# Grouped attention: the row maximum is subtracted by TensorE in PSUM

### What is the reference?

```python
def grouped(q, k, v):            # q: layernorm(x), k = v = ctx_512 (32 x 64 x 64)
    qh = q.reshape(b, s, 8, 4, 8).transpose(0, 2, 3, 1, 4)
    kh = k.reshape(b, s, 8, 8).transpose(0, 2, 1, 3)
    vh = v.reshape(b, s, 8, 8).transpose(0, 2, 1, 3)
    scores = einsum('bkgsd,bktd->bkgst', qh, kh) / sqrt(8)
    attn = softmax(scores, axis=-1)
    return einsum('bkgst,bktd->bkgsd', attn, vh)   # and x = x + this
```

### What was edited?

The negated maximum is stored as two bf16 numbers for each row and head: the rounded value and the rest. TensorE multiplies the bf16 identity by each of them, spread over the 64 keys by a stride of zero, and adds the products to the scores in PSUM: four matmuls of 128 x 512 for each unit, `lower`. VectorE's 128x1024 subtraction is gone; in its place stand two operations on 128x16. ScalarE's exponential now reads PSUM and writes SBUF. TensorE's order becomes turn n, lower n + 1, scores n + 2, mix n, and ScalarE's bring n, exponential n + 1. The second group of score matmuls no longer has `start=True`.

```diff
--- before.py
+++ after.py
@@ -2233,6 +2233,7 @@
         prob = sc.sb("g1_prob", [P, 2, H * S])
         probT = sc.sb("g1_probT", [P, 2, HP, P])
         best = sc.sb("g1_best", [P, 2, H])
+        most = sc.sb("g1_most", [P, 2, 2, H], BF16)
         rec = sc.sb("g1_rec", [P, 2, H])
         mix = sc.sb("g1_mix", [P, 2, D])
         score_ps = sc.ps("g1_score_ps", [P, 2, 2, 512])
@@ -2248,6 +2249,7 @@
         zturned = s("zturned")
         qT_in = s("qT_in")
         done = s("done")
+        lowered = s("lowered")
         halves = [slice(b * S, (b + 1) * S) for b in range(2)]
 
         with nc.Block() as block:
@@ -2299,14 +2301,23 @@
                     t, u = n // 2, n % 2
                     pe.wait_ge(keys, before + 1)
                     pe.wait_ge(qT_in, t + 1)
-                    pe.wait_ge(shifted, before + n + 1)
+                    if n >= 2:
+                        pe.wait_ge(exped, before + n - 1)
                     for g in range(2):
                         for b in range(2):
                             for r in range(2):
                                 rows = slice(b * S + r * 4 * GD, b * S + (r + 1) * 4 * GD)
                                 i = nc.tensor.matmul(score_ps[halves[b], u, r, g * 4 * S:(g + 1) * 4 * S], qT[rows, t % 2, u * 2 + g, :],
-                                                     kbd[rows, t, :, :].rearrange("p h k -> p (h k)"), start=True, stop=True, skip_group_check=True)
+                                                     kbd[rows, t, :, :].rearrange("p h k -> p (h k)"), start=g == 0, stop=True, skip_group_check=True)
                     i.then_inc(scores, 1)
+
+                def lower(n):
+                    pe.wait_ge(shifted, before + n + 3)
+                    for r in range(2):
+                        for part in range(2):
+                            i = nc.tensor.matmul(score_ps[:, n % 2, r, :], K["ident_b"], most[:, n % 2, part, r * KVH:(r + 1) * KVH].unsqueeze(2).broadcast_to([P, KVH, S]),
+                                                 start=False, stop=True, skip_group_check=True)
+                    i.then_inc(lowered, 1)
 
                 def turn(n):
                     pe.wait_ge(exped, before + n + 1)
@@ -2329,9 +2340,12 @@
                 turn_z(1)
                 score(0)
                 score(1)
+                lower(0)
                 pe.wait_ge(framed, 3)
                 for n in range(NU):
                     turn(n)
+                    if n + 1 < NU:
+                        lower(n + 1)
                     if n % 2 and n // 2 + 2 < NT:
                         turn_z(n // 2 + 2)
                     if n + 2 < NU:
@@ -2353,8 +2367,9 @@
                     act.activation(qT[:, t % 2, :, :], turn_ps[:, 0:QG * S].rearrange("p (g t) -> p g t", g=QG), ACT.Copy).then_inc(qT_in, 1)
 
                 def exponent(n):
-                    act.wait_ge(shifted, before + n + 3)
-                    act.activation(prob[:, n % 2, :], prob[:, n % 2, :], ACT.Exp, scale=GD ** -0.5).then_inc(exped, 1)
+                    act.wait_ge(lowered, n + 1)
+                    act.wait_ge(turned, before + n + 1)
+                    act.activation(prob[:, n % 2, :], score_ps[:, n % 2, :, :].rearrange("p c k -> p (c k)"), ACT.Exp, scale=GD ** -0.5).then_inc(exped, 1)
 
                 def bring_probT(n):
                     act.wait_ge(turned, before + n + 3)
@@ -2364,13 +2379,12 @@
                 bring_q(0)
                 bring_q(1)
                 exponent(0)
-                exponent(1)
                 for n in range(NU):
                     bring_probT(n)
+                    if n + 1 < NU:
+                        exponent(n + 1)
                     if n % 2 and n // 2 + 2 < NT:
                         bring_q(n // 2 + 2)
-                    if n + 2 < NU:
-                        exponent(n + 2)
 
             @block.vector
             def _(dve):
@@ -2390,9 +2404,11 @@
                     score = score_ps[:, n % 2, :, :].rearrange("p c (h k) -> p (c h) k", k=S)
                     dve.tensor_reduce(best[:, n % 2, :], score, AX.X, ALU.max)
                     dve.drain()
-                    dve.wait_ge(turned, before + n + 1)
-                    dve.tensor_tensor(prob[:, n % 2, :].rearrange("p (h k) -> p h k", k=S), score,
-                                      best[:, n % 2, :].unsqueeze(2).broadcast_to([P, H, S]), ALU.subtract).then_inc(shifted, 1)
+                    if n >= 2:
+                        dve.wait_ge(lowered, n - 1)
+                    dve.tensor_scalar(most[:, n % 2, 0, :], best[:, n % 2, :], -1.0, None, ALU.mult)
+                    dve.drain()
+                    dve.scalar_tensor_tensor(most[:, n % 2, 1, :], best[:, n % 2, :], -1.0, most[:, n % 2, 0, :], ALU.mult, ALU.subtract).then_inc(shifted, 1)
 
                 def norm(n):
                     t, u = n // 2, n % 2
```

### What does the profiler show before the change?

How to read it: one execution, slowest core, us unless ns; L and a number is a source line. 1 busy time by engine, 2 the same in 40 slices (tenths; PEclk the granted TensorE clock), 3 DMA queues, 4 the chain that set the end, 5 groups by cost and what they waited for, 6 DMA issues and landing times. The chain is left out here.

```text
span 1468.1 us, 28166 instructions
## 1 busy us (share of the span) xinstructions
PE 1196.2 (81%) x10822; PEld 783.6 (53%) x10822; DVE 908.4 (62%) x1771; ACT 576.7 (39%) x1046; POOL 483.7 (33%) x439
## 2 busy tenths in 40 slices
PE   3788876698897788868999999999789788875655
PEld 1556653464664566644666666666455466652323
DVE  3788864524423455536748668666478776666886
ACT  2465654534422466623333324322123444443222
POOL 4766642223322133212232332232266400012332
PEclk9899996899999799969999999999899888886777
DMA  8000000000000122243122211221000000000000
GB/s 245 15 2 2 2 2 0 1 1 0 1 1 1 33 67 67 67 164 106 62 66 70 68 63 65 71 71 58 0 1 0 1 2 2 2 2 1 15 15 29
DMA packets 53987, 52.88 MB, mean 36 GB/s; under 512 B 27550, under 2 KB 39656, under 8 KB 53864
## 3 DMA queue, kind: packets, MB, share of 16 engines
q1 hardware_dynamic: 52728, 51.17, 11.4%
q10 hardware_dynamic: 1136, 0.03, 0.0%
HBM read 48.82 MB, written 2.36 MB: 35 GB/s over the span
## 5 line engine op out<-in xcount | busy, mean ns | idle before, releaser
L1643 POOL TENSOR_TENSOR moe_h_low<-moe_hid,moe_h_high 128x512 f16<-128x512 f32 x96 | 112.0, 1167 | 285.8 <-ACT moe_h_high L1767 285.8
L1762 ACT ACTIVATE moe_sg<-moe_slot_ps 128x512 f32<-128x512 f32 x96 | 57.2, 596 | 230.9 <-PE moe_slot_ps L1669 223.6
L1839 DVE SCALAR_TENSOR_TENSOR moe_tmp<-moe_slot_ps,moe_sg 128x512 f32<-128x512 f32 x96 | 66.2, 689 | 83.4 <-PE moe_slot_ps L1669 81.2
L1669 PE MATMUL moe_slot_ps<-moe_z_high,w_high 128*128 128x512 f16 x384 | 115.6, 383 | 0.0
L1669 PE MATMUL moe_slot_ps<-moe_z_high,w_low 128*128 128x512 f16 x384 | 115.1, 382 | 0.0
L1669 PE MATMUL moe_slot_ps<-moe_z_low,w_high 128*128 128x512 f16 x384 | 114.8, 381 | 0.0
L1677 PE MATMUL moe_out_ps<-w_high,moe_h_high 128*128 128x256 f16 (+1 forms) x384 | 105.2, 274 | 7.0 <-POOL moe_h_low L1643 7.0
L1677 PE MATMUL moe_out_ps<-w_high,moe_h_low 128*128 128x256 f16 (+1 forms) x384 | 105.2, 274 | 0.0
L1677 PE MATMUL moe_out_ps<-w_low,moe_h_high 128*128 128x256 f16 (+1 forms) x384 | 105.2, 274 | 0.0
L344 POOL TENSOR_TENSOR rr<-rr,cst 128x32 f32<-128x32 f32 x16 | 87.3, 5459 | 2.3
L1843 DVE TENSOR_TENSOR moe_hid<-moe_tmp,moe_wide_w 128x512 f32<-128x512 f32 x96 | 69.7, 726 | 24.0 <-issue 15.3
(11 more groups left out here) (347 smaller groups left out, 3072.2 us busy)
## 6 DMA issues: line engine op xcount, KB each, us to landing
moe_wide_w<-moe_shared_weights SPq DMA_DIRECT2D x64, 192.0 KB, 2.7
moe_wide_w<-moe_shared_weights SPq DMA_DIRECT2D x64, 128.0 KB, 2.9
moe_wide_w<-moe_shared_weights SPq DMA_DIRECT2D x64, 64.0 KB, 2.7
x_up_raw<-in_L_ffn_w_dram SPq DMA_DIRECT2D x16, 192.0 KB, 2.9
x_up_raw<-in_L_ffn_v_dram SPq DMA_DIRECT2D x16, 192.0 KB, 3.5
x_down_raw<-in_L_ffn_w_dram SPq DMA_DIRECT2D x8, 384.0 KB, 4.8
X<-in_x_dram SPq DMA_DIRECT2D x4, 512.0 KB, 4.8
mem<-in_L_attn_mem_w_dram SPq DMA_DIRECT2D x2, 1024.0 KB
```

The lines of the kernel that those rows point to most:

```text
L1643: pool.tensor_tensor(h_low[:, k % 2, :], hid[:, k % 2, :], h_high[:, k % 2, :], ALU.subtract).then_inc(lows, 1)
L1669: i = nc.tensor.matmul(slot_ps[:, b, x, :], ws[:, c, x, chunk_at(n)], zs[:, g % 2, c, :], start=k == 0, stop=k == 3 * C - 1)
L1762: act.activation(sg[:, k % 2, :], slot_ps[:, k % 2, 0, :], ACT.Silu, scale=1 / W_SCALE).then_inc(silu, 1)
L1839: dve.scalar_tensor_tensor(tmp[:, b, :], slot_ps[:, b, 1, :], H_SCALE / W_SCALE, sg[:, b, :], ALU.mult, ALU.mult).then_inc(taken, 1)
```

### How fast was the old version?

| what | value |
|---|---|
| median of 3 runs | 1474.27 us (1473.75 to 1480.48) |
| the profiled execution's own time | 1469.92 us |
| its span in the trace | 1468.1 us |
| PE, DVE, ACT, POOL busy over the span | 81%, 62%, 39%, 33% |
| first score matmul of the stage to last transpose of probabilities | 1162.0 to 1313.7 us |
| L2391, maximum, 32 times | 39.0 us busy, 1219 ns each |
| L2394, subtraction, 32 times | 39.2 us busy, 1225 ns each |
| L2402, reciprocal of 128x16, 32 times | 8.0 us busy, 249 ns each |
| L2357, exponential, 32 times | 33.8 us busy, 1057 ns each |

### Did it help?

Faster: a run takes 1.5% less time than it did.

The changed kernel takes 1452.6 us (1451.66 to 1455.32) against 1474.39 us before: a ratio of 0.9846, with a 95% interval of 0.9817 to 0.9875, or 22 us less. Its profiled execution took 1452.23 us, with a span of 1450.4 us.

What follows compares the result with a forecast made beforehand. TensorE was to become the grouped attention's bound: 4.3 to 4.5 us for a unit against 4.7, saving 6 to 12 us over 31 units at the full clock. Taking 9 us gave 1465 us, range 1455 to 1484 us.

Steps and rivals of the forecast that it cites:

- The change takes 1.23 us out of the ring: Grouped attention: VectorE's subtraction of 1.23 us leaves the ring; two small VectorE operations of about 0.25 us each enter it.
- a shorter ring of waits: Grouped attention: a ring over two units, scores through mix and transposes to scores again, sets the pace; no engine is full.
- something that merely fits: ScalarE in grouped attention: the exponential and the bring fit behind other work of TensorE; no gain was given for their order.
- The bound: Grouped attention after the change: TensorE becomes the bound, nearly without gaps, at 4.3 to 4.5 us for a unit.
- The overlap that this rests on: Maximum and small operations (1.9 us) just fit in the gap between scores and `lower`, behind mix and transposes (2.1 us).
- the new unit: One changed unit on TensorE at the full clock: 3.6 us, 3.4 as groups overlap, and with `lower` 4.3 to 4.5 us.
- The old unit: One of the grouped attention's 32 units before the change: 4.7 us each, about 145 us in all.
- The estimate for the products: Four 128x512 two-byte products added to each unit on TensorE: 0.9 to 1.2 us, from two overlapping ones at 0.59 us.
- the gain hang on the full clock: Grouped attention: 0.2 to 0.4 us less per unit, 6 to 12 us, if fuller TensorE gets the full clock mostly.
- The forecast slower side: Clock stays at 0.83: 4.3 us of work becomes 5.1, about 1487 us; chance of slower by over 0.5% was 0.22.

### Why was the prediction right in direction and too small in size?

- **What caused the 22 us.** The main cause is ScalarE's new order. ScalarE brings unit n's turned probabilities from PSUM before it takes the exponential of unit n + 1; it used to take that exponential first, and TensorE waited for the bring (1.57 us every second unit in most of the stage). With that order alone, and the subtraction still on VectorE, the kernel took 1438.6 us against 1473.6 us before, 35 us less. The move of the subtraction costs time. With the products on TensorE and the old order the kernel took 1489.4 us, 16 us more than before. On top of the new order the products make it 14 us slower (1452.6 against 1438.6 us).
- **The same by the stage alone.** The whole time varies by some microseconds in stages that no edit touches, so the stage, from its first statistics to its last addition, is the surer measure: 165.0 us before and 150.0 after, 129.4 with the order alone, 177.9 with the products and the old order. The order is thus worth 35.6 us, and the products cost 12.9 us with the old order and 20.6 with the new one. For a unit the order gives 1.15 us (4.68 to 3.53), and the products take 0.67 of it back (4.20). About 0.44 of the 1.15 is what the full clock gives by itself, as useless matmuls in TensorE's wait had the old kernel at 4.24 us; the other 0.71 is by difference the wait itself.
- **"The change takes 1.23 us out of the ring" was the step that failed.** The prediction ascribed the gain to a shorter ring of waits (scores, maximum, subtraction, exponential, bring, mix, transposes), and took the new order for something that merely fits. The subtraction left the ring, but the four products, `lower`, came in behind the transposes, and two small operations with them, and the removal by itself gained nothing: with the old order a unit took 5.07 us, against 4.68 before. VectorE had room for the subtraction: with the order alone it was busy for 9.0 us in ten, at 3.53 us for a unit. What the diff does to the order of one engine had to be priced by itself, and I did not do it.
- **The bound was right.** TensorE was forecast to run nearly without gaps, and it is busy for 10.00 us of ten. With half of the products left out a unit fell from 4.20 to 3.78 us, so nothing else sets the pace there. The overlap that this rests on, maximum and small operations behind mix and transposes, held narrowly: the second small operation ended 0.11 us before `lower` started. Its terms, 1.22 + 2 x 0.25 us, add to 1.7 and not to the 1.9 that the prediction has; from the end of the scores it took 1.8 us.
- **The term that was mis-sized is the new unit.** The old unit was taken as 4.7 us and measured 4.68. The new one was taken as 4.3 to 4.5 us, with about 4.4 used, and measured 4.20, so the loop gave 14.7 us where I had 9. The estimate for the products, 0.9 to 1.2 us (which on top of 3.4 makes 4.6 and not 4.5), was too high: they start 0.217 us apart, (1.03 - 0.379) / 3 from the duration of a group of four and the 379 ns of one, and so add 4 x 0.217 = 0.87 us. From the start of `lower` to the next group it is 0.96 us, but the transposes before it take 0.93 us from start to start in place of 1.02. The Trainium skill, page "TensorE: Matmul & The Clock Gate", section "Back-to-back issue gap", gives N / 2.4 + 2.5 ns for isolated matmuls, 216 ns for 512 columns; this trace agrees with that formula. The same section gives about 131 ns for 512 columns in a stream of weight loads and matmuls; these four have a weight load each and start 217 ns apart, so the measurement decides against that figure here.
- **The clock behaved as I had hoped.** I made the gain hang on the full clock, and it was granted 1.00 where it had been 0.83. That this is worth something by itself was shown by ten useless matmuls in the old kernel's wait: 1461.2 us against 1473.6, and 4.24 us for a unit. At the same full clock the old ring is thus as quick as the changed stage (4.24 against 4.20 us for a unit, 151.4 against 150.0 us for the stage). The old kernel itself, where it was granted 1.00, took 4.21 us for a unit: (1296.40 - 1287.98) / 2 from the starts of its transposes. So, with the full clock before, the change would have gained next to nothing in its stage. The whole time with the useless matmuls is still 8.6 us above the change's; its trace has 6.1 us of that ahead of the stage and 1.4 behind it, where no line of the kernel differs. The Trainium skill, same page, section "A second HAM failure mode: psum-queue depth-cycling", describes a TensorE that idles briefly and often between groups of matmuls and whose clock swings between its levels. The kernel before agrees, with a wait of 1.57 us in a stretch at 0.83; the change with the old order does not show it, with waits of 1.01 and 0.39 us and 1.00 throughout. The forecast slower side, 1487 us with the clock still at 0.83, did not come; it lay outside the stated range of 1455 to 1484 us, and 4.3 / 0.83 is 5.2 and not 5.1 us.
- **What lay outside my sum.** The last stage took 3.3 us less in the one trace than in the other, but it varied from 146.8 to 150.1 us over six kernels with the same code there, so I ascribe this to no part of the change. The profiled execution of before was itself 4.4 us below the median of its runs and that of after 0.4 below, so the traces show 17.7 us of the 21.8. With the stage's 15.0 us alone the time would have been about 1459 us, inside the range; these few microseconds, which no run ties to a part of the change, took the measured 1452.6 us below its 1455.

### What carries over to other kernels?

When a diff moves work to another engine and also changes the order of some engine's queue, price the two apart; here the order was worth 35 us and the moved work cost 13 to 21 us of its stage. Before an operation is taken off an engine, ask whether that engine or the place of a copy in ScalarE's in-order queue makes TensorE wait, since bringing out what is ready before starting what has just been produced needs no more work, and here it gave 35 us. When a stage is read at a granted clock below 1.00, compare with a stretch of the same stage at 1.00 first: part of the gain from a fuller TensorE can be the clock.

### What did the runs show of the hardware that was not expected?

The busy share of TensorE does not by itself tell the clock. The kernel before, in which it was busy for 8.4 us of ten with a wait of up to 1.57 us every second unit, was granted 0.83 in most windows; the change with ScalarE's old order, with 8.6 us of ten and waits of 1.01 and 0.39 us, was granted 1.00 in all windows of its steady part. The rows of the kernel before in such a low stretch, TensorE's timeline:

```profile
1219.13 1.11 PE L2324 MATMUL g_out_ps<-g_vk,g_probT 128*64 128x18 f32 x32 [1.57 <-ACT g_probT L2362]
...
1221.37 1.12 PE L2294 MATMUL g_turn_ps<-tab,g_z 64*64 64x64 f32 x16
1222.42 1.98 PE L2307 MATMUL g_score_ps<-g_kbd,g_qT 32*64 32x256 f32 x16
1224.33 1.12 PE L2324 MATMUL g_out_ps<-g_vk,g_probT 128*64 128x18 f32 x32
```

The turned queries take 1.12 us there and the scores 1.98 us, against 0.68 and 1.09 us at the full clock, so they run mostly at the lower of the clock's two levels (1.2 and 2.4 GHz). The mix right behind them is at 1.12 us again: the clock falls and recovers within a pair of units, and 0.83 is the mean over both.

The length of the wait before it does not by itself decide whether the clock falls. In the same trace two mixes waited 1.31 and 1.30 us; the transposes behind the first ran at the full clock, and those behind the second did not:

```profile
1238.75 1.11 PE L2324 MATMUL g_out_ps<-g_vk,g_probT 128*64 128x18 f32 x32 [1.31 <-ACT g_probT L2362]
1239.80 1.09 PE L2316 MATMUL g_probT_ps<-tab,g_prob 128*128 128x128 f32 x8
...
1247.17 1.11 PE L2324 MATMUL g_out_ps<-g_vk,g_probT 128*64 128x18 f32 x32 [1.30 <-ACT g_probT L2362]
1248.21 1.95 PE L2316 MATMUL g_probT_ps<-tab,g_prob 128*128 128x128 f32 x8
```

What does decide it stays open.

The kernel with one product had runs near 1442 and near 1451.5 us. Its mean granted clock over the whole kernel was 0.924 in both lower runs, and 0.914 and 0.919 in the upper ones, so the clock may have a part in it. Its one profile is of the faster kind, so where those 9 us arise is open too.
